# Fewer row maxima ahead of the first slot of an attention pipeline, and its first rotary steps moved back

## The edit

18 pieces instead of 26 are done ahead of slot 0. Slot 0 has six pieces (18 to 23), slots 1 to 4 three each, slots 5 and 6 two each; from there the pieces are where they were. All but the first piece of a slot stand between the two tiles of scores, as the second did before. The row of maxima of chunk 2 of head 0 moves into slot 1, where ScalarE copies it in place of VectorE. The rotary steps of the first pair stand in slots 3, 6, 9 in place of 0, 4, 8; the other five stay. The scores of units 0, 1 and 2 come after pieces 9, 12 and 16 in place of 12, 16 and 20.

```diff
--- before.py
+++ after.py
@@ -65,7 +65,8 @@
 SLOTS = 2 * UNITS
 TOTAL = PAIRS * SLOTS
 FIRST_TRANSPOSES = TOTAL - 1 + TURN_LAG
-FIRST_ROPE_SLOTS = (0, 4, 8, 12, 15, 18, 21, 24)
+FIRST_ROPE_SLOTS = (3, 6, 9, 12, 15, 18, 21, 24)
+FIRST_PIECES, EARLY_PER_SLOT = 18, 3
 ROPE_SLOTS = (-6, -1, 4, 8, 12, 16, 20, 24)
 ROPE_AT = {pair * SLOTS + at: (k, pair + 1) for pair in range(PAIRS - 1)
            for k, at in enumerate(ROPE_SLOTS if pair else FIRST_ROPE_SLOTS)}
@@ -96,7 +97,10 @@
 
 def pieces_of_slot(w):
 
-    return [divmod((w + AHEAD) * PER_SLOT + j, MAXES) for j in range(PER_SLOT) if (w + AHEAD) * PER_SLOT < H * MAXES]
+    if w < 0:
+        return []
+    done = [min(FIRST_PIECES + EARLY_PER_SLOT * (v + 1 if v else 0), (v + AHEAD) * PER_SLOT, H * MAXES) for v in (w, w + 1)]
+    return [divmod(p, MAXES) for p in range(*done)]
 
 
 def works_of_slot(w):
@@ -105,7 +109,7 @@
     for e, p in pieces_of_slot(w - 1):
         if p in CHUNK_MAXED:
             second.append(("mrow", CHUNK_MAXED[p], e))
-    for (e, p), place in zip(pieces_of_slot(w), (first, second)):
+    for (e, p), place in zip(pieces_of_slot(w), [first] + [second] * 5):
         place.append(("max", p, e))
     if rope_of_slot(w, 0):
         k, pair = rope_of_slot(w, 0)
@@ -123,7 +127,7 @@
 
 
 PROLOGUE = [("rope", r) for r in range(2 * ROPES)]
-for _p in range(AHEAD * PER_SLOT):
+for _p in range(FIRST_PIECES):
     PROLOGUE += [("max", _p)] + ([("mrow", CHUNK_MAXED[_p])] if _p in CHUNK_MAXED else [])
 
 WORKS, _n = [], len(PROLOGUE)
@@ -147,7 +151,7 @@
     else:
         BANKS.append(1 + _ring % RING_BANKS)
         _ring += 1
-SCORES_AFTER = (12, 16, 20)
+SCORES_AFTER = (9, 12, 16)
 
 
 def build(nc, x, wqT, wkT, wv, woT, mats, cols, rows, cosT, sinT, out):
@@ -438,7 +442,6 @@
             stack(0, 1, 0)
             mrow(0, 1)
             stack(0, 1, 1)
-            mrow(0, 2)
 
             def exchange(k, pair_):
 
@@ -1192,7 +1195,7 @@
                         rotate(a, e // 2, bank_of(n))
                     elif kind == "max":
                         t, k, _ = PIECES[a]
-                        if k == 0 and t % 4 == 0:
+                        if e and k == 0 and t % 4 == 0:
 
                             v.wait_ge(mrow_ready, chunk(e - 1, t // 4) + 1)
                         max_of(a, n, e)
```

## The computation

```python
q = einsum('bsd,qd->bsq', xn, wq); latent = einsum('bsd,ld->bsl', xn, w_kv_down)
k = einsum('bsl,ql->bsq', latent, w_k_up); v = einsum('bsl,ql->bsq', latent, w_v_up)   # 16 heads of 64
q = q * cos + rotate_half(q) * sin; k = k * cos + rotate_half(k) * sin
scores = einsum('bhsd,bhtd->bhst', q, k) / sqrt(64) + causal
out = einsum('bhst,bhtd->bhsd', softmax(scores), v)
x = x + einsum('bsq,dq->bsd', out, wo) + ffn(xn)
x = x + attn1(layernorm(x)) + ffn1(layernorm(x))
```

## The kernel as it stood

| what | value |
|---|---|
| median of 3 runs | 782.74 us (782.66 to 782.99) |
| the profiled execution | 782.08 us, span 780.3 us, mean granted clock 0.983 |
| busy: PE, DVE, POOL, ACT | 734.4 us (94%), 644.5 (83%), 613.8 (79%), 499.6 (64%) |
| chain of waits that ended last | PE 77%, DVE 15%, ACT 3%, issue 3% |
| one maximum of 512 columns without the mask, mean (L1109) | 686 ns, 384 of them |
| DMA `KL<-SG`, 128 KB, from issue to landing (median) | 2.3 us |

### Profiler output for the unedited kernel

One profiled execution on the slowest core, in us unless ns is written; L12 is line 12 of the kernel. 1 busy time (PEld: TensorE's weight loads), 2 busy tenths in 40 slices (PEclk: granted clock), 3 DMA queues, 4 the chain that ended last, 5 costly groups with the idle time before them and its releaser, 6 DMA issues.

```text
span 780.3 us, 24617 instructions
## 1 busy us (share of the span) xinstructions
PE 734.4 (94%) x9822; PEld 490.9 (63%) x9822; DVE 644.5 (83%) x1557; ACT 499.6 (64%) x914; POOL 613.8 (79%) x519
## 2 busy tenths in 40 slices
PE   4779988999999999999999999999999999999777
PEld 2335655766676666666776677666766677767434
DVE  7888788888989898888888898889898977683584
ACT  6755656466666676666656666766667666667554
POOL 1256989599988998799979998899989998989000
PEclk9889999999999999999999999999999999999999
DMA  9260122402042021412240204112330222000224
GB/s 265 63 158 29 36 77 55 103 36 69 30 105 61 29 83 48 105 42 70 56 110 30 69 30 114 52 42 71 78 88 30 82 62 64 3 2 3 55 59 103
DMA packets 34770, 52.00 MB, mean 67 GB/s; under 512 B 7264, under 2 KB 13024, under 8 KB 34656
## 3 DMA queue, kind: packets, MB, share of 16 engines
q1 hardware_dynamic: 34656, 50.43, 24.3%
HBM read 6.30 MB, written 1.05 MB: 9 GB/s over the span
## 4 chain that ended last, share of the span: by engine, by line
PE 77%; DVE 15%; ACT 3%; issue 3%; SPq 1%; DMA 1%; ACTq 0%; DVEq 0%
PE WK L602 13%; PE ST L624 13%; PE ST L625 13%; PE OO L644 7%; PE OO L642 7%; PE OO L646 7%; DVE MP L1109 4%; DVE WK L1105 2%; PE WK L654 2%; PE ST L628 2%; PE WK L611 1%; PE WK L590 1%; PE WK L591 1%; PE WK L592 1%; PE WK L678 1%
## 5 line engine op out<-in xcount | busy, mean ns | idle before, releaser
L1436 ACT ACTIVATE PR<-ST,SX 128x512 f32<-128x512 f32 (+3 forms) x640 | 382.8, 622 | 203.8 <-PE ST L625 123.0
L1625 POOL TENSOR_TENSOR PL<-PR 128x1024 f16<-128x1024 f32 x192 | 361.1, 1898 | 58.9 <-ACT PR L1436 57.6
L1109 DVE TENSOR_REDUCE MP<-WK 128x1 f32<-128x512 f32 x384 | 261.1, 686 | 63.7 <-PE WK L602 62.2
L642 PE MATMUL OO<-LS,PR 128*128 128x65 f16 x2176 | 231.6, 193 | 0.4 <-POOL PL L1630 0.2
L644 PE MATMUL OO<-LS,PR 128*128 128x64 f16 x2176 | 231.1, 193 | 0.0
L646 PE MATMUL OO<-LS,PL 128*128 128x65 f16 x2176 | 230.6, 192 | 0.0
L602 PE MATMUL WK<-KK,QS 128*128 128x512 f16 (+3 forms) x640 | 222.2, 349 | 5.1 <-DVE MP L1109 3.3
L624 PE MATMUL ST<-QS,KK 128*128 128x512 f16 (+3 forms) x640 | 222.9, 348 | 1.7 <-ACT PR L1436 1.5
L625 PE MATMUL ST<-QM,KL 65*128 65x512 f16 (+3 forms) x640 | 224.2, 351 | 0.0
L642 PEld LDWEIGHTS OO<-LS,PR 128*128 128x128 bf16 x2176 | 202.2, 97 | 28.1 <-POOL PL L1630 0.6
L644 PEld LDWEIGHTS OO<-LS,PR 128*128 128x128 bf16 x2176 | 200.7, 97 | 23.4 <-issue 0.6
(11 more groups left out here) (260 smaller groups left out, 808.4 us busy)
## 6 DMA issues: line engine op xcount, KB each, us to landing
RSW<-RA SPq DMA_DIRECT2D x112, 128.0 KB, 2.0
KK<-SG SPq DMA_DIRECT2D x62, 128.0 KB, 2.3
QS<-SG SPq DMA_DIRECT2D x60, 128.0 KB, 2.3
QM<-SG SPq DMA_DIRECT2D x30, 128.0 KB, 2.4
KL<-SG SPq DMA_DIRECT2D x30, 128.0 KB, 2.3
SG<-COS SPq DMA_DIRECT2D x16, 128.0 KB, 2.3
X<-x SPq DMA_DIRECT2D x4, 256.0 KB, 3.8
COS<-cosT SPq DMA_DIRECT2D x2, 512.0 KB, 6.2
```

Of the source, the lines that this page charges most:

```text
L642: pe.matmul(o, PH[:, b, j, ts], LS[:, k0 + j, 0:L + 1], start=(k0 + j + t == 0), stop=False, skip_group_check=True)
L1109: v.tensor_reduce(best, WK[:, bank_of(n), 0:w], AX.X, ALU.max).then_inc(piece_done, 1)
L1436: act.activation(PR[:, g % PBUF, j, n0:CH], ST[:, scores_bank(g, j), n0:CH], ACT.Exp, scale=SX[:, min(g // (2 * UNITS), 1):min(g // (2 * U ...
L1625: pool.tensor_tensor(PL[:, b, :, :], PR[:, b, :, :], PH[:, b, :, :], ALU.subtract).then_inc(low_probs, 2)
```

## Expected

TensorE was taken as the limit over most of the span, VectorE where the change acts. 5.1 - 1.0 - 2.1 - 0.7 = 1.3 us earlier gave 781.4 us, range 779.0 to 783.6 us.

## Timing with the edit

The kernel needs nearly the same time, 0.34% more.

The kernel with the change took 784.2 us (median of 18 runs, 781.37 to 786.71), the kernel before 781.33 us (18 runs beside them): a ratio of 1.0034, 95% interval 1.0022 to 1.0046. It is 2.7 us slower (0.0034 x 781.33), where 1.3 us faster was forecast. The new file is three lines longer, so L1109 of before is L1112 after, and L1187 is L1190.

What follows compares the result with a forecast made beforehand.

Steps and rivals of the forecast that it cites:

- 5.1 us of head start: Ahead of slot 0: eight pieces moved into slots 0 to 5, at 0.64 us each, start slot 0 about 5.1 us earlier.
- 1.0 us for the keys: Ahead of slot 0: first scores wait for low keys landing near 49.4 us, pieces 10 to 12 queue behind; about 1.0 us.
- 2.1 us paid back in the slots: First slots: moved pieces need 5.1 us of VectorE against 3.0 us of gaps, so slots lengthen by 2.1 us.
- 0.7 us for the closer rotary steps: Slots 3, 6, 9: steps three slots apart make TensorE wait for the halves to be added; 0.7 us taken.
- the opposite outcome in the forecast: Slots 0 to 11: late row, two or three steps costing 1.2 us each; about 783.9 us; slower by over 0.2%, chance 0.24.
- the row of maxima made in slot 1: Slots 1 to 3: chunk 2's row, made in slot 1 and needed in slot 3, lands late; no separate size given.
- The shift lasts to the end: From slot 12 on: a shift there should last to the end, since the slots behind are the same.

## Afterwards

### Why the prediction was wrong

The forecast was a gain of 1.3 us: 5.1 us of head start, less 1.0 us for the keys, 2.1 us paid back in the slots and 0.7 us for the closer rotary steps. The main cause of the 2.7 us lost in its place is the new slots of the first rotary steps. With these steps put back in the changed kernel, its time as a ratio to that of the kernel before goes from 1.0034 to 0.9999 (0.9986 to 1.0012); moved alone, with 26 pieces ahead of slot 0, they make the kernel 1.0050 times as long (1.0035 to 1.0065), 3.9 us.

The forecast missed by 4.0 us, and two of its terms share that about equally: the closer steps (2.7 us where 0.7 was taken) and the early scores (with the steps put back the same sum gives a gain of 2.0 us, and 0.1 us, within the noise, was measured).

Point by point:

- **The closer rotary steps, taken at 0.7 us: the term that failed.** In the change they cost 2.7 us. The forecast priced the closer spacing at one add of 0.69 us in all. But a step three slots behind another wants the bank in the same slot in which the halves of the other are added, and VectorE does that add behind the slot's first piece, whose product TensorE has only just made. In slot 9 TensorE makes that product at 80.6 us and starts the rotary product at 82.27 us, after one reduction and one add. The forecast had both parts in its own rows, 0.54 us of "issue" and 0.69 us of add, and counted the second alone, once; the 0.54 us are VectorE's reduction of that piece. Together they are 1.23 us, and slot 12, whose step did not move, became 1.24 us longer. With the halves of the first pair added one slot earlier the same slot lost nothing, and the ratio was 0.9998 (0.9983 to 1.0013). The slot starts jump by 1.89, 1.46 and 1.24 us across slots 6, 9 and 12, in part because the steps' own products moved into slots 6 and 9, and TensorE waits for added halves seven times in place of four, 6.1 us in place of 3.2. The price should have been counted for each of three steps, as the opposite outcome in the forecast did with 1.2 us each. For slot 9 the account is in part argued: with the earlier add its jump stayed at 1.31 us.
- **The eight pieces: a head start of 5.1 us, less 1.0 for the keys.** At slot 0 it was 2.1 us, so the early scores were the other undersized term. They waited for low keys until 50.27 us, near the 49.4 us expected, but piece 10 was reduced only at 52.62 us, behind the scores, and VectorE lost 3.14 us there; before, it lost 1.44 us at the like place. With the steps in their old slots and the first scores after pieces 12, 15 and 17, the head start was 4.05 us, counted from a maximum of VectorE near 47 us that both kernels reduce at the same place; with the scores after pieces 9, 12 and 16 it was 1.97 us. In a kernel that still does 26 pieces first, the early scores alone make slots 1 to 33 start 3.2 us later, part of which may be TensorE's clock (0.50 from 52 to 60 us, against 0.83 before), and the ratio is 1.0020 (1.0000 to 1.0039).
- **2.1 us paid back in longer slots.** Right to 0.4 us: with the rotary steps where they were, 1.7 us of the head start were paid back by slot 5, with the early scores and with the late ones. With the early scores that was nearly all there was; VectorE was busy 9.83 us of 10 from 60 to 70 us. The nearness is in part luck: the forecast counted gaps up to 76 us, but the moved pieces are all due by slot 5, and from slot 0 to slot 5 (61.31 to 73.06 us) the kernel before had 2.3 us of gaps and not 3.0.
- **The other side.** The forecast's strongest way to a slower kernel named the closer steps at 1.2 us each, and that was near; its 783.9 us all the same lie only 1.2 us above the 782.74 us it started from, less than half of what was lost. It also named the row of maxima made in slot 1, which cost only one wait of 0.3 us on its DMA.
- **The shift lasts to the end.** Right: +2.5 us at slot 13 and +2.9 at slot 46.

What the change could have given was shown: 18 pieces with the rotary steps in their old slots and the first scores after pieces 12, 15 and 17 ran at 0.9952 of the time before (0.9936 to 0.9967). Slot 20 starts 1.2 us earlier than before and slot 34 2.4 us earlier, of which 1.5 us came at slot 34 itself (see below). This execution was 1.15 us late already near 47 us, where its work does not differ yet; counted from there, slot 34 is 3.6 us earlier, close to the 3.8 us of the runs. The runs had a higher granted clock as well (median 0.988 against 0.984), and what that gave was not separated.

The low keys' transfer was sized at 2.3 us from issue to landing, the median of its line; that median is of 30 transfers of 128 KB. This one moves 256 KB and took 3.2 us, as the DMA view of the kernel after from 44 to 56 us shows (KB each, us to landing):

```profile
KL<-SG SPq DMA_DIRECT2D x1, 256.0 KB, 3.2
```

Its issue at 46.99 us and 3.2 us make 50.2 us, where TensorE went on. The Trainium skill, DMA: Bandwidth & Descriptors, section Anatomy of one DMA, gives for transfers issued by GpSimd about 2.0 us plus the bytes at 436 GB/s; an estimate from it is 2.6 us here. The trace does not quite agree, for a transfer of SyncE's queue while the engines moved others: 3.2 us.

### What to carry to other kernels

When a step of a pipeline is moved, look up in which slot its buffer comes free, and behind which work of the freeing engine: a step that wants the buffer in that same slot ties the two engines together, and in the one slot where the price stands alone it was 1.24 us, though the freeing operation itself takes 0.69 us. Freeing it earlier helps only as long as what the freeing waits for is there: with the halves added one slot earlier, VectorE waited 4.6 us for the DMA that exchanges them. Work moved out of a head start stays owed by the engine that does it: ask whether that engine has gaps later, and whether the new head leaves it idle while it waits. A median over a line's transfers says little about one that is larger than the others.

### What the runs showed of the hardware

TensorE's granted clock fell for a short stretch near slot 34 in some of these kernels and not in others. Busy time by stage there, in the kernel before:

```profile
134.00:136.00 2.00, 1.05 (x7) 0.50 (x6) 1.97 (x4) 1.33 (x3) 1.64 (x1) 1.00 0.00 0
136.00:138.00 2.00, 1.16 (x3) 0.43 (x4) 1.90 (x4) 0.00 (x0) 0.00 (x0) 0.67 0.00 1
138.00:140.00 2.00, 2.00 (x31) 1.90 (x30) 0.42 (x3) 0.69 (x1) 0.77 (x1) 0.50 0.00 0
```

and with 18 pieces, the old rotary slots and the later scores:

```profile
134.00:136.00 2.00, 0.21 (x2) 0.10 (x2) 2.00 (x3) 0.92 (x3) 0.70 (x1) 1.00 0.00 0
136.00:138.00 2.00, 2.00 (x40) 1.64 (x40) 1.40 (x4) 0.69 (x1) 0.34 (x1) 1.00 0.00 1
```

In both TensorE has little to do from 134 us while VectorE is full; in the first it comes out of that at half its clock (0.50, the level of 1.2 GHz), in the second at the full 2.4 GHz. From slot 33 to slot 34 the first took 6.13 us, the second 4.63 us. The kernel with the scores alone moved and the one with the halves added earlier gain the same 1.5 us there. So a shift of one or two microseconds made far ahead can change by 1.5 us at a gap behind it (seen in one profiled execution of each kernel), and times that differ by that much need the trace as well as the ratio.
